# A graph network of four message-passing layers: layer 0's fill on ScalarE's queue and a merge lag of four groups; small operands of the last edge stages in PSUM

## The chip, the cores and the metric

One core of a Trainium2 chip runs the whole network in one launch. The metric is device time in microseconds (us). The engines are TensorE (PE), VectorE (DVE), ScalarE (ACT), GpSimd (POOL) and SyncE (SP). Rows name instructions by line of the kernel, as L494.

## The reference

Node features x are 100000 x 32, with 25000 edges (src, dst). Each of four layers adds to x a convolution of h = relu(layernorm(x)). Cut to what matters:

```
layer 0: alpha = leaky(x_root[src] @ a1 + msg @ a2)         # msg: spline convolution of h[dst], 25 taps
         softmax of alpha over the edges with equal src, then segment_sum(msg * att, src)
         x = x + sum + h @ root_weight + bias
layer 1: x = x + maximum(segment_max(mlp(h[src], h[dst], edge_attr), dst), h)
layer 2: x = x + relu(segment_sum(gate * msg, dst) + h[src[last_e]] @ W)      # nodes with an edge in
layer 3: hc = relu(gcn_conv(h, W, b));  e = (hc[src] - hc[dst]) ** 2
         x = x + tanh(segment_sum(e, src) / max(count, 1))
```

## The kernel before

Edges lie as 128 partitions x 196 columns (T). A group is 4 columns (G), 512 edges; there are 49 groups (NG). Every stage walks over the 49 groups. Rows of nodes are fetched and stored by indirect DMAs issued by POOL, one per column: line 485 gathers x (8 per group, two sides), L494 reads and L499 writes the softmax state (4 each per group), L1788, L1937 and L1939 gather in the last edge stages, and L1251 adds a column's sums to a table in memory (4 per group).

**Layer 0** (`first_layer`). The table `softmax` holds for each node four slots of 32 sums, a denominator and a maximum. It is filled with an empty state by one DMA of 53 MB on SyncE's queue (L441), issued behind the loads of edges and weights and ahead of the three writes of the transposed keys (L445). SyncE then waits until these are stored (`s_kt`) and in a loop per group loads the group's keys, spread to all partitions, and clears a piece of the table `maxes` (`keys_and_clears`, L449 ff). There are two key buffers.

VectorE's body for group g weighs the four columns of g (`weigh`: the product of TensorE's 25 taps per output in PSUM with the edge's coefficients, L725, and a sum, L733), compares the group's keys with each other (L765), begins the layernorm of g + 1, finishes the softmax inside the group g - 1, and merges the partial result of group g - LAG0 into the state of its nodes: `merge` and `merge_end`, once for columns 0 and 1 in the middle of the body and once for columns 2 and 3 at its end. A merge waits for POOL's state reads, and ends in L717, which signals `merged`. The partial results stand in `part`, one buffer for each group of the lag.

POOL gathers x for the first LEAD0 = 16 groups, then waits for the indices and for the fill (`s_zero`). In its loop over groups it waits for the writes of the group before, reads the state of a pair of columns, gathers two columns of x of group g + 16, the same for the other pair; then for each pair waits for `merged`, writes the state and gathers two more columns. The order of state reads and writes must stay, since groups may share nodes.

**The last edge stages.** `conv_edges` and `square_edges` run `gather_and_add` (L1235 ff) on POOL: gathers three groups ahead, then the four adds of the group before. VectorE's body per group compares keys (`equal_keys`, L1218 ff: three kinds of pairs of columns and `same`), normalizes, scales and adds a bias. Between the groups it works off a third of a chunk of all nodes (`AllNodes`, 33 chunks of 3072 nodes, 16 of them in conv_edges), which reads the tables of layers 0 to 2 and stores x after layer 2. Its small operands (`share`, `total`, `rstd`, bias) and the keys lie in SBUF; big intermediates are borrowed from tables no longer used, with names H and kept in the rows. TensorE and ScalarE serve both.

Of the kernel before, what the change touches and what calls it, by code (L numbers as in the profile page):

```python
# [6 lines left out]
ALU = mybir.AluOpType  # L7
# [38 lines left out]
LAG0 = 2  # L46
LEAD0 = 16
# [243 lines left out]
def first_layer(nc, t, M):  # L291

    with ExitStack() as ctx:
# [53 lines left out]
        part = [sb(f"part{u}", [P, G, W]) for u in range(2)]  # L347
# [40 lines left out]
        def _(sp):  # L388
# [38 lines left out]
            for i in range(2):  # L427
# [30 lines left out]
        def _(pool):  # L458
# [42 lines left out]

            pool.wait_ge(s_node, 16 * 2 * PARTS)
# [25 lines left out]
        def _(act):  # L528
# [4 lines left out]
            def body(g, u, i):  # L533
# [9 lines left out]
                if live(g - 1):  # L543
                    act.wait_ge(sums_ready, g)
                    nc.scalar.activation(part[1 - u][:, :, 0:F + 1], psV[:, :, :], ACT.Copy).then_inc(part_ready, 1)
# [11 lines left out]

            norm.square(act, 0)
# [64 lines left out]
        def _(dve):  # L623
            s = Steps(dve, s_set)
# [74 lines left out]
            def merge(pair, g, v):  # L699
                mine = part[v][:, 2 * pair:2 * pair + 2, :]  # L700
# [9 lines left out]
            def merge_end(pair, g, v):  # L710
                mine = part[v][:, 2 * pair:2 * pair + 2, :]
# [23 lines left out]
            def body(g, u, i):  # L735
# [5 lines left out]
                if live(g - 1):  # L741
# [3 lines left out]
                    s.done(nc.vector.reduce_max(part[1 - u][:, :, MAX], masked[:, :, :], AX.X))  # L745
                    s.sync()
                    nc.vector.tensor_tensor(less[:, :], alpha[:, :], part[1 - u][:, :, MAX], ALU.subtract).then_inc(less_ready, 1)
# [5 lines left out]
                if live(g - LAG0):  # L753
                    merge(0, g - LAG0, u)
                if live(g + 1):
                    norm.sum_squares(dve, g + 1)
                if live(g - LAG0):
                    merge_end(0, g - LAG0, u)
# [19 lines left out]
                if live(g - LAG0):  # L778
                    merge(1, g - LAG0, u)
                    merge_end(1, g - LAG0, u)  # L780

            nc.vector.sem_inc(keys_free, 2)
# [434 lines left out]
def equal_keys(nc, M, name, g, rows, same, cross):  # L1217

    mine = M.key[name][:, cols(g)]
# [51 lines left out]
def third_layer(nc, t, M):  # L1271
    with ExitStack() as ctx:
# [151 lines left out]
        def _(dve):  # L1424
# [30 lines left out]
            def body(g, u, i):  # L1455
# [26 lines left out]
                equal_keys(nc, M, "dst", g, keys[:, u, :, :], same, cross).then_inc(keys_free, 1)  # L1482
# [28 lines left out]
class AllNodes:  # L1511
# [3 lines left out]
    def __init__(self, nc, t, M, sb, ps, sem, first, count):  # L1515
# [25 lines left out]
        self.gaps, self.fade, self.dens, self.share = (sb(k, [P, KB, SLOTS]) for k in ("n_gaps", "n_fade", "n_dens", "n_share"))  # L1541
        self.den1 = sb("n_den1", [P, KB])
        self.total, self.ssq, self.root, self.rstd = (sb(k, [P, KB]) for k in ("n_total", "n_ssq", "n_root", "n_rstd"))
# [605 lines left out]
```

## Time and profile before

| what | value |
| --- | --- |
| median of 3 runs | 4898.0 us (4897.74 to 4898.02) |
| profiled execution | 4901.7 us |
| its span | 4899.9 us |
| PE busy | 2088.3 us (43%) |
| DVE busy | 3371.7 us (69%) |
| ACT busy | 1204.7 us (25%) |
| POOL busy | 3596.3 us (73%) |
| granted TensorE clock, mean | 0.61 |

Busy time is that of instructions on the engine; issuing a DMA on SP or ACT is not counted, but POOL's indirect DMAs are its instructions, and busy. Layer 0 lies from 0 to about 1149, layer 1 to about 2250, layer 2 to about 3150, conv_edges to about 3850, square_edges to about 4775, and the last pass over the nodes behind it.

### The profile page before, as it was taken

How to read it: one execution, taken by the hardware profiler on the slowest of the kernel's cores; microseconds unless marked ns; L12 is line 12 of the kernel's file. 1: busy time of each engine (PE TensorE's matmuls, PEld its weight loads, DVE VectorE, ACT ScalarE, POOL GpSimd, SP SyncE). 2: the span in 40 equal slices, each digit the busy share in tenths (PEclk: the TensorE clock that was granted, in tenths of full speed). 3: DMA queues.
4: the chain of work that ended last, by engine and by line, in shares of the span. 5: the costliest groups of instructions: out<-in, count | busy, mean ns of one | idle time of the engine just before them, and what ended most of it. 6: DMA issues, size and time to landing. Idle time of an engine off the chain costs nothing. (4 is left out here: it accounts for less than half of the span.)

```text
span 4899.9 us, 35296 instructions
## 1 busy us (share of the span) xinstructions
PE 2088.3 (43%) x7610; PEld 1477.2 (30%) x7610; DVE 3371.7 (69%) x9504; ACT 1204.7 (25%) x2584; POOL 3596.3 (73%) x3174
## 2 busy tenths in 40 slices
PE   1366656672222122224766666444444243333330
PEld 0133323331111111112444444344443233333320
DVE  3477777884555655556777777588888577777775
ACT  0122222331222222221222222222222122222222
POOL 7577777545777777776777777677777688888865
PEclk7677787875555555555667776655555555555555
DMA  7622222222333333332333333355555354455548
GB/s 300 248 80 80 79 78 79 78 85 72 100 93 98 101 89 101 100 89 54 64 64 65 65 65 64 67 139 139 139 140 137 79 125 101 104 120 113 112 92 331
DMA packets 396081, 530.44 MB, mean 108 GB/s; under 512 B 248681, under 2 KB 281498, under 8 KB 381146
## 3 DMA queue, kind: packets, MB, share of 16 engines
q1 hardware_dynamic: 108746, 283.12, 17.1%
q0 software_dynamic: 166208, 97.04, 15.4%
q10 hardware_dynamic: 120912, 148.02, 9.4%
q8 instruction: 61, 1.00, 0.1%
q14 instruction: 154, 1.26, 0.1%
HBM read 337.20 MB, written 190.72 MB: 108 GB/s over the span
## 5 line engine op out<-in xcount | busy, mean ns | idle before, releaser
L1251 POOL DMA_INDIRECT sums<-e_part,sum_at x392 | 631.8, 1612 | 166.3 <-issue 114.3
L1229 PE MATMUL e_psV<-e_V,e_same 128*128 128x33 f32 x1176 | 313.6, 357 | 369.7 <-ACT e_part L1966 324.1
L1385 PE MATMUL e_psB<-e_WB,e_hT 128*128 128x512 f32 x392 | 321.3, 916 | 238.6 <-DVE e_prod L1449 238.5
L1229 PEld LDWEIGHTS e_psV<-e_V,e_same 128*128 128x128 f32 x1176 | 271.4, 281 | 435.3 <-issue 322.8
L287 PE MATMUL e_psT<-ident,e_h 128*128 128x128 f32 x294 | 105.1, 425 | 670.2 <-ACT e_h L1802 309.0
L1231 PE MATMUL e_psV<-e_V,e_cross 128*128 128x33 f32 x1764 | 390.1, 356 | 0.0
L586 PE MATMUL e_psX<-e_WB,e_hT 128*128 128x425 f32 x392 | 261.1, 759 | 257.7 <-DVE e_prod L725 234.5
L1251 POOL DMA_INDIRECT square_sums<-e_part,square_at x196 | 315.8, 1611 | 72.7 <-issue 58.5
L287 PE MATMUL e_psT<-ident,H 128*128 128x128 f32 x98 | 33.7, 447 | 772.0 <-ACT H L280 772.0
L1231 PEld LDWEIGHTS e_psV<-e_V,e_cross 128*128 128x128 f32 x1764 | 357.3, 281 | 0.0
L499 POOL DMA_INDIRECT softmax<-e_new,softmax_at x196 | 193.7, 988 | 181.0 <-DVE e_new L717 130.5
L894 POOL DMA_INDIRECT maxes<-e_new,max_at x196 | 223.8, 1142 | 93.5 <-issue 66.0
L258 ACT ACTIVATE e_sq<-e_diff 128x256 f32<-128x256 f32 x147 | 61.2, 416 | 928.7 <-DVE e_diff L253 928.7
L287 PEld LDWEIGHTS e_psT<-ident,e_h 128*128 128x128 f32 x294 | 53.7, 202 | 738.9 <-ACT e_h L1802 313.4
L1788 POOL DMA_INDIRECT e_R<-sums,src_half x196 | 209.7, 1070 | 78.4 <-issue 54.3
L989 DVE TENSOR_TENSOR e_new<-e_old,kept 128x66 f32<-128x66 f32 x98 | 22.6, 231 | 348.3 <-DMA e_old<-maxes,max_at 348.3
L1937 POOL DMA_INDIRECT e_CS<-sums,src_half x196 | 209.6, 1069 | 69.0 <-issue 47.8
L1344 POOL DMA_INDIRECT e_MX<-maxes,node_src x196 | 199.6, 1018 | 72.3 <-issue 49.7
L287 PEld LDWEIGHTS e_psT<-ident,H 128*128 128x128 f32 x98 | 14.2, 205 | 785.5 <-ACT H L280 785.5
L883 POOL DMA_INDIRECT e_ST<-softmax,node_src x196 | 196.5, 1003 | 65.1 <-issue 59.2
L889 POOL DMA_INDIRECT e_old<-maxes,max_at x196 | 191.8, 979 | 70.5 <-issue 58.9
L1939 POOL DMA_INDIRECT e_RD<-sums,node_dst x196 | 199.7, 1019 | 59.7 <-issue 59.7
(308 smaller groups left out, 7882.6 us busy)
## 6 DMA issues: line engine op xcount, KB each, us to landing
H<-softmax ACTq DMA_DIRECT2D x33, 1632.0 KB, 9.2
softmax<-H SPq DMA_DIRECT2D x1, 53312.0 KB, 144.7
e_nA<-maxes ACTq DMA_DIRECT2D x33, 1584.0 KB, 8.9
maxes<-zeros SPq DMA_DIRECT2D x49, 1056.0 KB, 6.1
sums<-zeros SPq DMA_DIRECT2D x49, 528.0 KB, 5.2
e_keys<-keyT_src SPq DMA_DIRECT2D x98, 256.0 KB, 3.6
e_keys<-keyT_dst SPq DMA_DIRECT2D x98, 256.0 KB, 3.6
d_S<-square_sums SPq DMA_DIRECT2D x17, 792.0 KB, 8.6
```

Source lines behind the costliest of these rows:

```text
L287: last = self.nc.tensor.transpose(psT[:, n, :], rows.rearrange("p a f -> p (a f)"), self.M.ident[:, :])
L586: nc.tensor.matmul(psX[j % 2][0][:, 0:cut], hT[:, 1, :], w[:, 0:cut], start=True, stop=True)
L883: nc.gpsimd.indirect_dma_start(out=ST[u][:, j, :, :].rearrange("p k w -> p (k w)"), out_offset=None, in_=M.softmax, in_offset=rows_at(M.no ...
L894: nc.gpsimd.indirect_dma_start(out=slots(M.maxes, SLOTS), out_offset=rows_at(M.max_at, G * g + j), in_=new[j // 2][:, j % 2, :], in_offset ...
L1229: last = nc.tensor.matmul(psV[:, j, :], same[:, j, :], V[:, j, 0:width], start=True, stop=j == G - 1)
L1231: last = nc.tensor.matmul(psV[:, j, :], cross[:, CROSSED.index((j, k)), :], V[:, k, 0:width], start=False, stop=k == G - 1)
L1251: nc.gpsimd.indirect_dma_start(out=sums, out_offset=rows_at(at, G * g + j), in_=part[g % 2][:, j, :], in_offset=None, compute_op=ALU.add). ...
L1344: return nc.gpsimd.indirect_dma_start(out=MX[u][:, j, :, :].rearrange("p k w -> p (k w)"), out_offset=None, in_=M.maxes, in_offset=rows_at ...
L1385: nc.tensor.matmul(psB[j % 2][:, :, :].rearrange("p f b -> p (f b)"), hT[:, 0, :], WB2[:, j, :, :].rearrange("p f b -> p (f b)"), start=Tr ...
L1788: return nc.gpsimd.indirect_dma_start(out=R[u][:, j, :], out_offset=None, in_=slots(M.sums, 2), in_offset=rows_at(M.src_half[0], G * g + j))
L1937: return nc.gpsimd.indirect_dma_start(out=CS[u][:, j, :], out_offset=None, in_=slots(M.sums, 2), in_offset=rows_at(M.src_half[1], G * g + j))
L1939: return nc.gpsimd.indirect_dma_start(out=RD[u][:, j - G, :, :].rearrange("p k w -> p (k w)"), out_offset=None, in_=M.sums, in_offset=rows ...
```

## The change

It touches layer 0 and the last two edge stages. In layer 0 the fill is issued by ScalarE, after the weights, the stored keys and the first two key loads have landed; the merge lags by four groups with four `part` buffers; 20 groups of x are gathered ahead, and the others are spread evenly over 43 groups; the loop on POOL reads the state of the next group's pair right behind the write of this one's; the clears of `maxes` lag by ten groups; `keys_free` is raised at the start of VectorE's program instead of behind its setup.

```diff
-LAG0 = 2
-LEAD0 = 16
+LAG0 = 4
+LEAD0 = 20
+CLEAR_LAG = 10
...
-        part = [sb(f"part{u}", [P, G, W]) for u in range(2)]
+        part = [sb(f"part{u}", [P, G, W]) for u in range(LAG0)]
...
-            sp.wait_ge(s_empty, 1)
-            sp.dma_start(M.softmax.rearrange("(p a r) w -> p a (r w)", p=P, a=NT // P // CR),
-                         along(empty_rows[:, :, :, :].rearrange("p r k w -> p (r k w)"), NT // P // CR)).then_inc(s_zero, 16)
...
             def keys_and_clears(g, u, i):
-                sp.wait_ge(keys_free, g + 1)
-                sp.nop(nofuse=True)
-                spread_keys(sp, M, "src", keys, u, g, keys_in)
-                clear_rows(sp, M, (M.maxes,), g, cleared)
-
-            each_group(keys_and_clears)
+                if live(g):
+                    sp.wait_ge(keys_free, g + 1)
+                    sp.nop(nofuse=True)
+                    spread_keys(sp, M, "src", keys, u, g, keys_in)
+                if live(g - CLEAR_LAG):
+                    clear_rows(sp, M, (M.maxes,), g - CLEAR_LAG, cleared)
+
+            each_group(keys_and_clears, extra=CLEAR_LAG)
...
+            later = [(g, j) for g in range(LEAD0, NG) for j in range(2 * G)]
+            spread = NG - LAG0 - 2
+            place = [0]
+
+            def ahead(g, k):
+
+                until = min(len(later), len(later) * (4 * g + k + 1) // (4 * spread))
+                for h, j in later[place[0]:until]:
+                    if j == 0:
+                        start_x(h)
+                    gather_x(h, (j,))
+                place[0] = until
...
+            for n in range(2):
+                gather_state(0, (2 * n, 2 * n + 1))
             for g in range(NG):
-                more = g + LEAD0 < NG
-                ahead = lambda a, b: gather_x(g + LEAD0, range(a, b)) if more else None
-                if more:
-                    start_x(g + LEAD0)
-                for n in range(2):
-                    wait(pool, state_out[2 * n], 16 * g)
-                    wait(pool, state_out[2 * n + 1], 16 * g)
-                    pool.nop(nofuse=True)
-                    gather_state(g, (2 * n, 2 * n + 1))
-                    ahead(2 * n, 2 * n + 2)
                 for n in range(2):
                     pool.wait_ge(merged, 2 * g + n + 1)
                     pool.nop(nofuse=True)
                     scatter_state(g, (2 * n, 2 * n + 1))
-                    ahead(4 + 2 * n, 6 + 2 * n)
+                    ahead(g, 2 * n)
+                    ahead(g, 2 * n + 1)
+                    if live(g + 1):
+                        pool.wait_ge(state_out[2 * n], 16 * g + 16)
+                        pool.wait_ge(state_out[2 * n + 1], 16 * g + 16)
+                        pool.nop(nofuse=True)
+                        gather_state(g + 1, (2 * n, 2 * n + 1))
...
+            act.wait_ge(s_empty, 1)
+            act.wait_ge(s_w, 16 * n_weights[0])
+            act.wait_ge(s_kt, 48)
+            for u in range(2):
+                act.wait_ge(keys_in[u], 16)
+            act.nop(nofuse=True)
+            act.dma_start(M.softmax.rearrange("(p a r) w -> p a (r w)", p=P, a=NT // P // CR),
+                          along(empty_rows[:, :, :, :].rearrange("p r k w -> p (r k w)"), NT // P // CR)).then_inc(s_zero, 16)
```

In the last edge stages the small operands of `AllNodes` (share, total, the second rstd, the bias), the stage's keys, `dinv` and `b3row` lie in one PSUM bank, `n_small`. Bias, keys and b3row are copied there at the start; share, total, rstd and dinv are written there by their instructions. The instructions are the same in number and shape but for the copies.

```diff
+        small = ps("n_small", [P, KB * SLOTS + 2 * KB + 2 * F + T + 2 * G])
+        self.share = small[:, 0:KB * SLOTS].rearrange("p (k q) -> p k q", q=SLOTS)
+        self.total = small[:, KB * SLOTS:KB * SLOTS + KB]
+        self.rstd = small[:, KB * SLOTS + KB:KB * SLOTS + 2 * KB]
+        lo = KB * SLOTS + 2 * KB
+        self.bias0, self.b3row = small[:, lo:lo + F], small[:, lo + F:lo + 2 * F]
+        self.key, self.dinv = small[:, lo + 2 * F:lo + 2 * F + T], small[:, lo + 2 * F + T:]
...
-                equal_keys(nc, M, "dst", g, keys[:, u, :, :], same[g % 2], cross[g % 2]).then_inc(keys_free, 1)
+                equal_keys(nc, nodes.key, g, keys[:, u, :, :], same[g % 2], cross[g % 2]).then_inc(keys_free, 1)
...
-                s.done(nc.vector.tensor_tensor(scaled[:, :, :], both[:, :, :], rep(dinv[:, :], F), ALU.mult))
-                s.sync()
-                nc.vector.tensor_tensor(biased[:, :, :], scaled[:, :, :], along(M.b3row[:, :], 2 * G), ALU.add).then_inc(biased_ready, 1)
+                s.done(nc.vector.tensor_tensor(scaled[:, :, :], both[:, :, :], rep(nodes.dinv, F), ALU.mult))
+                s.sync()
+                nc.vector.tensor_tensor(biased[:, :, :], scaled[:, :, :], along(nodes.b3row, 2 * G), ALU.add).then_inc(biased_ready, 1)
```

## Rows read from the trace of the kernel before

**Rows 1.** The page's slices: busy tenths of POOL in 40 slices.

```profile
POOL 7577777545777777776777777677777688888865
```

**Rows 2.** Windows: span, length, busy us (count) per engine, clock, DMA, GB/s.

```profile
900.00:1146.00 246.00, 148.51 (x436) 81.87 (x436) 193.69 (x509) 75.25 (x181) 116.23 (x119) 0.79 0.22 69
3190.00:3850.00 660.00, 304.76 (x1348) 268.93 (x1348) 556.57 (x1411) 171.44 (x443) 503.12 (x368) 0.53 0.55 130
3854.00:4775.00 921.00, 346.64 (x1433) 307.26 (x1433) 686.08 (x1783) 227.79 (x579) 725.12 (x588) 0.51 0.50 112
```

**Rows 3.** Timeline of SyncE's queue: start us, us to issue, what.

```profile
34.89 0.60 SPq L441 DMA_DIRECT2D softmax<-H  x1
35.54 117.17 SPq L445 DMA_DIRECT2D keyT_src<-H  x1
...
180.83 0.34 SPq L227 DMA_DIRECT2D e_keys<-keyT_src  x1
```

**Rows 4.** DMA issues of the page: count, KB each, median us to landing.

```profile
softmax<-H SPq DMA_DIRECT2D x1, 53312.0 KB, 144.7
...
e_keys<-keyT_src SPq DMA_DIRECT2D x98, 256.0 KB, 3.6
...
e_old<-softmax,softmax_at POOLq DMA_INDIRECT x196, 2.4
```

**Rows 5.** Timeline of DVE: start us, us, what, [idle before <-releaser].

```profile
184.27 0.69 DVE L765 TENSOR_TENSOR e_same<-e_keys,key_src 128x512 f32<-128x512 f32 x1 [119.26 <-DMA e_keys<-keyT_src]
...
198.46 0.68 DVE L765 TENSOR_TENSOR e_same<-e_keys,key_src 128x512 f32<-128x512 f32 x1
...
994.38 0.68 DVE L765 TENSOR_TENSOR e_same<-e_keys,key_src 128x512 f32<-128x512 f32 x1
...
1011.74 0.68 DVE L765 TENSOR_TENSOR e_same<-e_keys,key_src 128x512 f32<-128x512 f32 x1
```

**Rows 6.** Timeline of POOL, in layer 0.

```profile
182.05 0.95 POOL L494 DMA_INDIRECT e_old<-softmax,softmax_at  x1 [0.31 <-issue]
...
211.08 1.00 POOL L499 DMA_INDIRECT softmax<-e_new,softmax_at  x1 [19.02 <-DVE e_new L717]
...
245.84 0.95 POOL L494 DMA_INDIRECT e_old<-softmax,softmax_at  x1 [0.30 <-issue]
...
266.21 0.95 POOL L494 DMA_INDIRECT e_old<-softmax,softmax_at  x1 [0.30 <-issue]
...
1000.33 0.97 POOL L499 DMA_INDIRECT softmax<-e_new,softmax_at  x1 [6.56 <-DVE e_new L717]
```

**Rows 7.** Timeline, the end of layer 0 and the next layer's first gather.

```profile
1119.24 0.23 DVE L717 TENSOR_TENSOR e_new<-e_kept,e_added 128x66 f32<-128x66 f32 x1
...
1141.49 0.23 DVE L717 TENSOR_TENSOR e_new<-e_kept,e_added 128x66 f32<-128x66 f32 x1
...
1149.10 0.99 POOL L883 DMA_INDIRECT e_ST<-softmax,node_src  x1 [4.22 <-POOLq L293]
```

**Rows 8.** POOL instructions by line: ns min/median/max, first and last start.

```profile
L1251 POOL DMA_INDIRECT square_sums<-e_part,square_at x196: 1542/1575/1893, 3906.3 to 4769.1; - x196
...
L1937 POOL DMA_INDIRECT e_CS<-sums,src_half x196: 940/1036/1336, 3854.0 to 4713.4; - x196
```

**Rows 9.** Groups of POOL in 3190 to 3850: count, busy us, mean ns, idle.

```profile
L1251 POOL DMA_INDIRECT sums<-e_part,sum_at x192 | 313.2, 1631 | 96.8 <-issue 51.7 <-DMA sums<-e_part,sum_at 32.2 <-ACT e_part L1819 10.8
```

**Rows 10.** Timeline of POOL in square_edges.

```profile
4201.60 1.37 POOL L1939 DMA_INDIRECT e_RD<-sums,node_dst  x1 [0.31 <-issue]
...
4219.23 0.94 POOL L1939 DMA_INDIRECT e_RD<-sums,node_dst  x1 [0.30 <-issue]
```

**Rows 11.** Groups of DVE in 4000 to 4700.

```profile
L1631 DVE TENSOR_TENSOR H<-H,e_n_share 128x384 f32<-128x384 f32 x96 | 46.0, 550 | 0.0
...
L1667 DVE TENSOR_TENSOR e_nA<-e_nA 128x384 f32<-128x384 f32 x52 | 25.4, 548 | 0.0
...
L1650 DVE TENSOR_TENSOR kept<-e_n_psR,e_n_rstd 128x384 f32<-128x384 f32 x24 | 12.3, 552 | 1.2
```

More of the change, by code:

```diff
@@ L544, in body @@
                     act.wait_ge(sums_ready, g)
-                    nc.scalar.activation(part[1 - u][:, :, 0:F + 1], psV[:, :, :], ACT.Copy).then_inc(part_ready, 1)
+                    nc.scalar.activation(part[(g - 1) % LAG0][:, :, 0:F + 1], psV[:, :, :], ACT.Copy).then_inc(part_ready, 1)
                 if live(g + 1):
@@ L697, in _, with merge @@
             s = Steps(dve, s_dve)
-            def merge(pair, g, v):
-                mine = part[v][:, 2 * pair:2 * pair + 2, :]
+            def merge(pair, g):
+                mine = part[g % LAG0][:, 2 * pair:2 * pair + 2, :]
                 o, n = old[pair], new[pair]
@@ L708, in merge, with merge_end @@
                 nc.vector.tensor_tensor(gaps[:, 1, :], mine[:, :, MAX], n[:, :, MAX], ALU.subtract).then_inc(gaps_ready, 1)
-            def merge_end(pair, g, v):
-                mine = part[v][:, 2 * pair:2 * pair + 2, :]
+            def merge_end(pair, g):
+                mine = part[g % LAG0][:, 2 * pair:2 * pair + 2, :]
                 o, n = old[pair], new[pair]
@@ L744, in body @@
                     s.sync()
-                    s.done(nc.vector.reduce_max(part[1 - u][:, :, MAX], masked[:, :, :], AX.X))
+                    s.done(nc.vector.reduce_max(part[(g - 1) % LAG0][:, :, MAX], masked[:, :, :], AX.X))
                     s.sync()
-                    nc.vector.tensor_tensor(less[:, :], alpha[:, :], part[1 - u][:, :, MAX], ALU.subtract).then_inc(less_ready, 1)
+                    nc.vector.tensor_tensor(less[:, :], alpha[:, :], part[(g - 1) % LAG0][:, :, MAX], ALU.subtract).then_inc(less_ready, 1)
                 if live(g):
@@ L753, in body @@
                 if live(g - LAG0):
-                    merge(0, g - LAG0, u)
+                    merge(0, g - LAG0)
                 if live(g + 1):
@@ L778, in body @@
                 if live(g - LAG0):
-                    merge(1, g - LAG0, u)
-                    merge_end(1, g - LAG0, u)
-            nc.vector.sem_inc(keys_free, 2)
+                    merge(1, g - LAG0)
+                    merge_end(1, g - LAG0)
             dve.wait_ge(x_in[0], 16 * 2 * G)
@@ L1214, with equal_keys @@
 CROSSED = ((0, 1), (2, 3), (0, 2), (0, 3), (1, 2), (1, 3))
-def equal_keys(nc, M, name, g, rows, same, cross):
-    mine = M.key[name][:, cols(g)]
+def equal_keys(nc, key, g, rows, same, cross):
+    mine = key[:, cols(g)]
     nc.vector.tensor_tensor(cross[:, 0:2, :], rows.rearrange("p (h two) k -> p two h k", two=2)[:, 0, :, :],
@@ L1481, in body @@
                 wait(dve, sums_ready, g)
-                equal_keys(nc, M, "dst", g, keys[:, u, :, :], same, cross).then_inc(keys_free, 1)
+                equal_keys(nc, M.key["dst"], g, keys[:, u, :, :], same, cross).then_inc(keys_free, 1)
                 weigh(g, u, 3)
@@ L1639, in vector @@
             s.done(self.in_parts(2, lambda b: nc.vector.tensor_tensor(
-                acc[1][:, b, :], X[:, b, :], along(M.bias0[:, :], KB // 2), ALU.add)))
+                acc[1][:, b, :], X[:, b, :], along(self.bias0, KB // 2), ALU.add)))
             s.sync()
@@ L1871, in _ @@
             last.then_inc(ones_ready, 1)
+            s.done(nc.vector.tensor_copy(nodes.key, M.key["dst"][:, :]))
             dve.wait_ge(ones_ready, 1)
@@ L2015, in edges @@
                 s.sync()
-                s.done(nc.vector.tensor_tensor(factor[:, :], norm.rstd[:, :], dinv[:, G:2 * G], ALU.mult))
+                s.done(nc.vector.tensor_tensor(factor[:, :], norm.rstd[:, :], nodes.dinv[:, G:2 * G], ALU.mult))
                 s.sync()
@@ L2032, in _ @@
             last.then_inc(ones_ready, 1)
+            s.done(nc.vector.tensor_copy(nodes.key, M.key["src"][:, :]))
+            s.done(nc.vector.tensor_copy(nodes.b3row, M.b3row[:, :]))
             nc.vector.sem_inc(keys_free, D)
```

20 lines of the change are left out of this document (11 added, 9 removed).

## The prediction

> **What bounds the kernel now.** I read the slices of the page first [rows 1]: POOL is near eight tenths busy almost throughout. A POOL instruction here is an indirect DMA of 0.95 to 1.6 us, and the next starts 0.30 us behind it, so eight tenths is full. The stretches confirm it [rows 2]: in layer 0's tail (900 to 1146) POOL is busy 116 of 246 us and VectorE (DVE) 194; in conv_edges (3190 to 3850) 503 of 660, with 368 pauses of 0.30 us 614; in square_edges (3854 to 4775) 725 of 921, with 588 pauses 902. So the change touches three regimes.
>
> Layer 0 opens with a stall. SyncE issues the fill of softmax at 34.89; the key writes behind it on the same queue take 117.17 us to issue, and the first key load goes out at 180.83 [rows 3]. The fill needs 144.7 us [rows 4]. DVE, busy with group 0 until 65, idles 119.26 us for these keys [rows 5]. POOL fills the time with its 128 x gathers, reads its first state at 182.05, and idles 19.02 us for DVE [rows 6]. From there to group 33 POOL is full: 16 indirect DMAs per group take 266.21 - 245.84 = 20.37 us, 1.273 each [rows 6]. Then the x gathers are used up and DVE sets the pace: 1011.74 - 994.38 = 17.36 us per group, POOL waiting 6.56 us at a time [rows 5, 6]. The first layer is thus POOL-bound, then DVE-bound, and neither engine's slack reaches the other half.
>
> **The change part by part.**
>
> *The fill moves to ScalarE's queue.* SyncE's last weight issue ends at 34.9. Three key writes of some 0.4 us (a key load's issue takes 0.34, [rows 3]) and a landing near 3 give 39; two key loads (3.6 us each to landing, [rows 4]) give 44, when ScalarE issues the fill, 9 us later than before. It ends near 44 + 145 = 189; the keys that now move beside it add at most some 10 us. ScalarE issues no other DMA in this layer, so nothing queues behind it there. Behind its new waits stand all its own instructions, and through them TensorE and DVE; but they end at 44, and DVE gets to its key wait only at 65, so I cost them at 0, and at 5 if each of the three steps before is late. SyncE's other loads don't stand behind the fill any more, and POOL's wait for it is taken up next. DVE goes on from 66 at the rate without merges, 198.46 - 184.27 = 14.2 us per group [rows 5], and reaches the first merge, now in body 4, near 66 + 57 = 123. There it waits for the state rows. If SyncE's key loads were still held until the fill ends, DVE would take up body 2 near 193 and need 2.5 x 14.2 = 36 us: 229, about when the first state arrives anyway (below). So this doubt is worth -1 to +5 us.
>
> The Trainium skill bears on this (DMA: Bandwidth & Descriptors, Issuing engines are not separate DMA queues): DMAs from different engines run on the same 16 engines and interleave. By this the fill gets no faster, only the key loads get a share; the trace's 144.7 us for the fill is what I keep. No row of before has an SP load beside a large ACT store.
>
> *Lead 20 instead of 16.* 32 more gathers come before the first state read: 182.05 + 32 x 1.273 = 222.8. The fill has ended by then (189 to 199), so POOL never waits for it. The first merge ends near 222.8 + 6 = 229.
>
> *Lag 4 and spread gathers.* The remaining 29 x 8 = 232 gathers are spread over 43 groups, 5.4 per group, so POOL issues 13.4 instead of 16 and then 8. At 1.273 that is 17.1 us, just under DVE's 17.36. Does one wait for the other? Behind a merged pair POOL does 2 scatters, 2.7 gathers and 2 state reads, 6.7 x 1.273 = 8.5 us, plus some 0.8 to react; the rows land 2.4 later [rows 4], near +12, and DVE wants them a full 17.36 on. Its other pair comes half a period on, 8.7. So there are 5 us of slack, and I take 17.4. From below the period is POOL's 17.1, from above 18.5 if each of the two hand-overs costs half a microsecond.
>
> Sum: DVE merges group 0 in body 4 and group 44 in body 48, the last with weighing: 229 + 44 x 17.4 = 995. The rest of that body is half a period, 9: 1004. Then four merge-only groups instead of two; two took 1141.49 - 1119.24 = 22.3 [rows 7], so 44.5: 1048. The next layer's first gather comes 1149.10 - 1141.49 = 7.6 later [rows 7]: 1056 against 1149. **Layer 0: -93 us.** Bounds: POOL never idle gives 222.8 + 624 x 1.273 + 7.6 = 1025, -124; a period of 18.5 adds 44 x 1.1 = 48, -45. The clears of maxes, ten groups late, leave 10 x 1056 KB for the end, which at the fill's rate (53312 KB in 144.7) is 29 us, while DVE has 60 to go: nothing, and if they had to wait for the last merge, 29. The fourth part buffer costs nothing in time.
>
> *Small operands in PSUM (conv_edges, square_edges).* No instruction gets shorter: the product with a PSUM input, L1650, takes 552 ns for 384 elements, the one with two SBUF inputs, L1631, 550 [rows 11]. What can change is POOL. A gather takes 0.940 us at best, an add 1.542 [rows 8]. One gather, beside DVE's comparison of keys (two SBUF inputs), took 1.37; one beside a reduce and then a two-input subtraction, 0.94 [rows 10]. The excess over the best: square_edges 725.1 - 392 x 0.940 - 196 x 1.542 = 54.4 us; conv_edges 503.1 - 192 x 1.542 - 176 x 0.940 = 41.6 [rows 2, 8, 9]. Which share goes? In 4000 to 4700, DVE instructions with two SBUF inputs are 26 lines. Ten change (shares, total, rstd, bias, equal_keys, scaled, biased): 201 us, L1631 the largest. Sixteen stay: 204 us, L1667 the first [rows 11]. So half: 27 and 21 us. The bounds are 0 (the excess has another cause) and these. In square_edges POOL is full and gets nearly all; some of the excess lies beside one-input work, so I take 20. In conv_edges POOL has 46 us of idle time, the end of a step that waits for DVE or a landing, so half: 10. The new copies (196 keys, two rows of 32) are four or five DVE instructions below 0.4 us at the start of a stage: under 1 us. **PSUM: -30 us.**
>
> The Trainium skill states the mechanism (SBUF — State Buffer, Who interferes with whom): a Vector instruction with two SBUF inputs contends with a GpSimd instruction that reads SBUF, one with at most one SBUF input does not. Of rows 10 the 1.37 agrees with it; the 0.94, partly beside two-input work, shows that it does not hold every time. The same section also infers that descriptor generation needs the write interface, which tensor_tensor does not take; by that the PSUM part brings nothing, which is the first rival.
>
> **Total.** The profiled execution took 4901.7 us (span 4899.9), 3.7 above the median 4898.0. 4901.7 - 93 - 30 = 4779; less 3.7, **4775**.
>
> **The rivals.**
> - *The PSUM part brings nothing.* The excess of POOL is then memory or queue jitter. For: the 0.94 of [rows 10]. Against: the 1.37 there, and an excess of 54 us in a stage where DVE is busy all along. 4775 + 30 = **4805**.
> - *POOL and DVE trip over each other in layer 0.* Both need 17.1 to 17.4, so jitter on either adds. For: there is no slack in sum. Against: slack of 5 us per hand-over. Period 18.5: 4775 + 48 = **4823**.
> - *The fill or the lag does not pay.* If the first merge came only at 229 and DVE had been held throughout at POOL's old 20.37, nothing is gained in layer 0: 4775 + 93 = **4868**. Against: the gathers per group do fall.
> - *More than forecast*: POOL sets layer 0 at its floor and all excess goes: 4775 - 31 - 18 = **4726**; halfway, 4750, is more likely.
> - *Slower: reading a repeated operand from PSUM is slow.* The changed DVE work is 201 us over 38.7 groups, 5.2 per group, in square_edges and about 4.5 in conv_edges. Were it to double, DVE's busy time alone (686 / 49 and 557 / 49 per group, [rows 2]) would be 14.0 + 5.2 = 19.2 against the 18.8 a group takes now, and 11.4 + 4.5 = 15.9 against 13.5: +20 and +118. 4901.7 - 3.7 - 93 + 138 = **4943**. It outweighs layer 0 once a changed instruction takes some 90% more (conv_edges then 1.9 us per group longer). Against: every row with a PSUM input has the time of its size; but none has the repeated one there.
>
> **How the numbers follow.** Forecast 0.57, no PSUM gain 0.17, hand-overs 0.13, more than forecast 0.07, layer 0 not paying 0.03, slower 0.03. The predicted time is the forecast's. 4745 to 4822 holds the first two and most of the next two. What a measurement can tell from no change is 0.2%, 10 us; only the slower case and an unforeseen tie of gains lie above -10: faster 0.95, same 0.02, slower 0.03.
>
> **What would show it.** Layer 0: DVE busy between 66 and 120, then idle until about 227; L494 first near 223; L765 every 17.4 us; layer 1's first gather near 1056. The fill beginning near 44 and its landing still 145. conv_edges some 650 long and square_edges near 900, POOL's busy time there falling from 725 to some 700, changed DVE lines at their old durations. A layer 0 period above 18, or POOL's busy time unmoved, would make the prediction wrong.

## The result and the profile after

The changed kernel takes 4835.7 us (4835.07 to 4836.53) against 4897.9 for the kernel before in the same comparison: a ratio of 0.9871 [0.986, 0.9883], 62 us. The prediction was 4775, so about half of the forecast gain came. The profiled execution took 4835.1 us, its span is 4833.3.

The page of the changed kernel (its digits are POOL's busy tenths in 40 slices); they answer to [rows 1].

```profile
span 4833.3 us, 35304 instructions
...
POOL 7777777755777777776777777677777677777765
```

POOL starts the layer without the dip of before, and its first digits are still sevens, but two fives follow (slices 9 and 10, 967 to 1208 us): the end of layer 0. By the first POOL instruction of each stage, with the predicted values worked out from the prediction's terms:

| boundary | before | predicted | after |
| --- | --- | --- | --- |
| first state read | 182.0 | 222.8 | 223.5 |
| layer 1's first gather | 1149.1 | 1056 | 1109.9 |
| conv_edges, length | 708.0 | 698 | 709.3 |
| square_edges, first gather to last add | 915.1 | 895 | 889.3 |

The layers between take what they took (layer 1's first gather to conv_edges' first: 1996.9 before, 1993.2 after). The gap is nearly all in layer 0: 39 us gained there instead of 93.

The start of layer 0, timelines of SyncE, ScalarE and POOL in the changed kernel; they answer to [rows 3, 6].

```profile
34.79 0.34 SPq L443 DMA_DIRECT2D keyT_src<-H  x1
...
38.52 1.19 SPq L228 DMA_DIRECT2D e_keys<-keyT_src  x2
...
42.84 0.61 ACTq L575 DMA_DIRECT2D softmax<-H  x1
...
223.54 0.95 POOL L494 DMA_INDIRECT e_old<-softmax,softmax_at  x1 [0.30 <-issue]
...
229.46 1.00 POOL L499 DMA_INDIRECT softmax<-e_new,softmax_at  x1 [1.20 <-DVE e_new L737]
```

The issue of 117 us is gone, the fill starts at 42.84 and lands in 146.3 us, and the first write goes out at 229.5. All of this is as forecast (44, 145, 222.8, 229). DVE's comparisons of keys for the first four groups start every 14.0 us, from 64.5 to 106.5. So the key loads were not held by the fill.

Then the steady part. Comparisons of keys (L785, one a group), and one pause of POOL with what stands before it:

```profile
367.48 0.68 DVE L785 TENSOR_TENSOR e_same<-e_keys,key_src 128x512 f32<-128x512 f32 x1
...
384.35 0.68 DVE L785 TENSOR_TENSOR e_same<-e_keys,key_src 128x512 f32<-128x512 f32 x1
...
403.34 0.68 DVE L785 TENSOR_TENSOR e_same<-e_keys,key_src 128x512 f32<-128x512 f32 x1
```

```profile
514.74 0.99 POOL L499 DMA_INDIRECT softmax<-e_new,softmax_at  x1 [0.31 <-issue]
...
515.24 0.53 SPq L223 DMA_DIRECT2D maxes<-zeros  x1
516.03 0.98 POOL L499 DMA_INDIRECT softmax<-e_new,softmax_at  x1 [0.30 <-issue]
517.32 0.99 POOL L485 DMA_INDIRECT X<-in_x_dram,node_dst  x1 [0.30 <-issue]
518.62 0.97 POOL L485 DMA_INDIRECT X<-in_x_dram,node_dst  x1 [0.30 <-issue]
519.89 0.95 POOL L485 DMA_INDIRECT X<-in_x_dram,node_src  x1 [0.30 <-issue]
522.09 0.95 POOL L494 DMA_INDIRECT e_old<-softmax,softmax_at  x1 [1.25 <-issue]
```

The period is 16.9 in some groups and 19.0 in others; from body 4 (232.3) to body 45 (974.6) it is 742.3 / 41 = 18.10. The clear of `maxes`, 1056 KB, goes out between the two state writes. The next state read, which by the program waits for these writes to land, starts 1.25 us behind the gather instead of 0.30. There are 23 such pauses of 1.0 to 2.6 us ahead of state reads between 375 and 947 (the row calls them "issue", since no engine's event ends them), and none before 375; the first clear goes out at 303. Together these pauses are 37.6 us, 30.7 more than 23 of 0.30. The view by line says how long a write takes to land:

```profile
L499 POOL DMA_INDIRECT softmax<-e_new,softmax_at x196: 966/992/1190, 229.5 to 1099.8; - x196
...
DMA to landing us min/median/max: 2.1/2.2/6.8
```

Taken apart by the clears' own times, the 79 state writes that were under way together with a clear took 3.8 us to land as a median, and the other 117 took 2.2; the longest of 6.8 us stand beside a burst of clears at the end of the layer (below), and before it the longest is 6.0.

In the kernel before a clear went out in each group too (writes landed in 2.1/2.8/5.2 us), but between a pair's writes and its next reads POOL issued six other operations (four gathers, and the other pair's writes or reads). In the changed loop only the two or three gathers lie between.

Three more things at the end of the layer. DVE waits for x twice, the last eleven clears go out in a row, and the merge-only groups are longer. First DVE's waits:

```profile
987.81 0.42 DVE L252 TENSOR_REDUCE e_total<-X 128x8 f32<-128x256 f32 x1 [5.92 <-DMA X<-in_x_dram,node_dst]
...
1015.07 0.42 DVE L252 TENSOR_REDUCE e_total<-X 128x8 f32<-128x256 f32 x1 [10.36 <-DMA X<-in_x_dram,node_dst]
```

The clears, which SyncE issues without a key load between them once the keys are all loaded, and POOL's wait for the write issued at 1023.10:

```profile
1000.99 17.21 SPq L223 DMA_DIRECT2D maxes<-zeros  x11
...
1030.65 0.99 POOL L494 DMA_INDIRECT e_old<-softmax,softmax_at  x1 [6.57 <-DMA softmax<-e_new,softmax_at]
```

The last of them lands at 1033.7. The last three gathers of x, issued from 1006.1 to 1008.6, take 6.4 to 6.7 us to land beside them, so a part of DVE's second wait is theirs.

Then the merge-only groups:

```profile
1072.26 0.99 POOL L494 DMA_INDIRECT e_old<-softmax,softmax_at  x1 [1.98 <-DMA softmax<-e_new,softmax_at]
...
1079.06 0.99 POOL L494 DMA_INDIRECT e_old<-softmax,softmax_at  x1 [1.95 <-DMA softmax<-e_new,softmax_at]
...
1099.80 0.97 POOL L499 DMA_INDIRECT softmax<-e_new,softmax_at  x1 [0.30 <-issue]
1109.88 0.99 POOL L902 DMA_INDIRECT e_ST<-softmax,node_src  x1 [9.12 <-POOLq L294]
```

A pair takes 6.8 us, a group 13.6, against 11.1 before (half of the 22.3 us of two, [rows 7]); in each pair POOL stands 1.95 us for the landing of the write that it has just issued.

The pause of 9.12 us ahead of layer 1 is nearly all one instruction. When a stage ends, POOL's sequencer executes a DRAIN, and all engines go on behind it. The view of that line, first of the kernel before, then of the changed one (its length in ns three times, then its start):

```profile
L293 POOLq DRAIN  x1: 1859/1859/1859, 1146.3 to 1146.3; - x1
```

```profile
L294 POOLq DRAIN  x1: 6759/6759/6759, 1102.2 to 1102.2; - x1
```

So the drain is 4.9 us longer, which is the whole difference of the pauses (9.12 against 4.22 [rows 7]).

### The profile page after: what moved, and what is told of

The parts are those of the page before. It is cut to its first block and busy times, and to the rows that moved or that the text cites. A ratio compares the mean times of both kernels' runs of the same rounds, so it can differ in the third digit from the quotient of the medians.

```text
span 4833.3 us, 35304 instructions
## 1 busy us (share of the span) xinstructions
PE 2080.2 (43%) x7610; PEld 1471.9 (30%) x7610; DVE 3361.1 (70%) x9509; ACT 1204.3 (25%) x2584; POOL 3559.6 (74%) x3174
## 5 line engine op out<-in xcount | busy, mean ns | idle before, releaser
L1270 POOL DMA_INDIRECT sums<-e_part,sum_at x392 | 621.4, 1585 | 182.9 <-issue 111.9
L913 POOL DMA_INDIRECT maxes<-e_new,max_at x196 | 223.5, 1140 | 93.6 <-issue 66.0
L494 POOL DMA_INDIRECT e_old<-softmax,softmax_at x196 | 196.0, 1000 | 114.6 <-issue 78.3
L1816 POOL DMA_INDIRECT e_R<-sums,src_half x196 | 200.8, 1025 | 81.0 <-issue 54.1
L1965 POOL DMA_INDIRECT e_CS<-sums,src_half x196 | 198.0, 1010 | 68.9 <-issue 47.3
L499 POOL DMA_INDIRECT softmax<-e_new,softmax_at x196 | 194.7, 994 | 72.4 <-issue 58.2
L485 POOL DMA_INDIRECT X<-in_x_dram,node_src x196 | 193.8, 989 | 67.5 <-issue 62.1
## 6 DMA issues: line engine op xcount, KB each, us to landing
softmax<-H ACTq DMA_DIRECT2D x1, 53312.0 KB, 146.3
```

The costliest lines, as they stand in the source:

```text
L494: nc.gpsimd.indirect_dma_start(out=old[j // 2][:, j % 2, :], out_offset=None, in_=slots(M.softmax, SLOTS), in_offset=rows_at(M.softmax_at, ...
L913: nc.gpsimd.indirect_dma_start(out=slots(M.maxes, SLOTS), out_offset=rows_at(M.max_at, G * g + j), in_=new[j // 2][:, j % 2, :], in_offset ...
L1270: nc.gpsimd.indirect_dma_start(out=sums, out_offset=rows_at(at, G * g + j), in_=part[g % 2][:, j, :], in_offset=None, compute_op=ALU.add). ...
L1816: return nc.gpsimd.indirect_dma_start(out=R[u][:, j, :], out_offset=None, in_=slots(M.sums, 2), in_offset=rows_at(M.src_half[0], G * g + j))
L1965: return nc.gpsimd.indirect_dma_start(out=CS[u][:, j, :], out_offset=None, in_=slots(M.sums, 2), in_offset=rows_at(M.src_half[1], G * g + j))
```

## The experiments

All times stand beside the kernel before, run on the same chip: 4898.7 for e1 to e4, 4899.2 for e5 to e8, 4901.2 for e9 to e12. The ratios are to it; a difference between two variants is one of their medians, and where the kernel before differs between them (by up to 3.3 us) the stages of the traces decide. "Last write" is the last L499 of layer 0 (its line moves by a few in variants).

**e1: all clears behind the last merge.**

```diff
-                if live(g - CLEAR_LAG):
-                    clear_rows(sp, M, (M.maxes,), g - CLEAR_LAG, cleared)
...
+            sp.wait_ge(merged, 2 * NG)
+            sp.nop(nofuse=True)
+            for g in range(NG):
+                clear_rows(sp, M, (M.maxes,), g, cleared)
```

> The changed kernel with all 49 clears of maxes behind layer 0's last merge instead of one per group beside the merges. Theory C (a clear, 6 us on all DMA engines, makes the state writes land late, and POOL waits for them ahead of the next state read): within layer 0 the key comparison comes every 16.9 to 17.2 us also after group 12, POOL's pauses ahead of the state reads shrink from 1.2-2.5 us to 0.3, and the last merge comes 30 to 40 us sooner than in the changed kernel (1097). Theory R (POOL and VectorE trip over each other with no DMA's help): the period stays near 18.2 and the last merge at 1097. By both the clears at the end, 53 MB at 370 GB/s, add some 140 us, so that the total is near 4940 by C and 4975 by R; what counts is the time inside the layer.

Measured: 4917.4, ratio 1.0039 [1.0025, 1.0054]. The last write moved from 1099.8 to 1060.0, and the 49 clears then took 130 us until layer 1's first gather at 1190.2. The period fell from 18.10 to 17.25. So the clears cost 40 us where they stood (41 x 0.85 = 35 in the period, the rest at the end of the layer), by delaying state writes, though no engine waits for a clear. The total is below both expectations; the test lies in the period and the last write, and both came close to theory C.

**e2: each clear waits until the last writes have landed.** SyncE's step g waits until column 1's state writes of the first g - 4 groups have landed; so a clear starts between two bursts of writes.

```diff
                 if live(g - CLEAR_LAG):
+                    sp.wait_ge(state_out[1], 16 * min(g - 4, NG))
+                    sp.nop(nofuse=True)
                     clear_rows(sp, M, (M.maxes,), g - CLEAR_LAG, cleared)
```

> The changed kernel; each clear of maxes also waits until column 1's state write of a group has landed, half a period behind the key load, so that it is over before the next write's landing is asked for. Theory C: the collisions go, period near 17.1, total 4800 to 4812 (24 to 35 us below the changed kernel's 4835.7). Theory R: nothing changes, 4835 within 5.

Measured: 4804.5, ratio 0.9807 [0.9791, 0.9824]: 31 us below the changed kernel, by one wait more on SyncE. The period is 17.25, as in e1. Timeline of SyncE and POOL in e2 (lines are two further on):

```profile
489.74 0.99 POOL L501 DMA_INDIRECT softmax<-e_new,softmax_at  x1 [0.30 <-issue]
491.04 0.99 POOL L501 DMA_INDIRECT softmax<-e_new,softmax_at  x1 [0.30 <-issue]
492.33 0.99 POOL L487 DMA_INDIRECT X<-in_x_dram,node_src  x1 [0.30 <-issue]
493.30 0.53 SPq L223 DMA_DIRECT2D maxes<-zeros  x1
...
496.15 0.95 POOL L496 DMA_INDIRECT e_old<-softmax,softmax_at  x1 [0.30 <-issue]
...
1060.22 0.97 POOL L501 DMA_INDIRECT softmax<-e_new,softmax_at  x1 [0.30 <-issue]
1077.91 0.99 POOL L904 DMA_INDIRECT e_ST<-softmax,node_src  x1 [16.72 <-POOLq L294]
```

The write of 491.04 lands at 493.24, the clear goes out behind it, and the read at 496.15 starts on time. POOL has no pause above 0.36 us between 239 and 961. The last clears now go out from 988 to 1065, beside the last writes and behind them: the last clear lands at 1076.8, and layer 1 waits 16.72 us.

**e3: the fill alone.** The kernel before, with the fill on ScalarE's queue and `keys_free` raised early; lag 2, lead 16, the old loop.

> The kernel before with the fill alone moved to ScalarE's queue (behind weights, keys and the first key loads) and keys_free raised early; lag 2, lead 16, POOL's old loop and the old clears. VectorE is two groups ahead when the first state arrives. My theory (the time of layer 0 is POOL's own work plus its idle time): the fill then ends at 189 while POOL's 128 gathers are done at 182, so POOL waits 7 us, but its 19 us of waiting for VectorE behind the first reads goes: -12 us, 4886; with two groups done in advance the part bound by VectorE starts with less to do, but POOL's gathers end only with group 33, so nothing more. Rival (VectorE's head start is worth its two groups of 14 us): 4870.

Measured: 4893.4, ratio 0.9991 [0.9981, 1.0], beside an expected 4886 and a rival's 4870. POOL waited 16 us for the fill (first state read 197.8), and the period stayed 20.37. Layer 1 started at 1140.4, 8.7 us earlier: POOL's stalls for DVE of 19.02 [rows 6] and 3.99 us in the first group went, and the 16.00 for the fill came, which leaves 7. So the 117 us of free queue are worth nearly nothing while POOL is full. What pays in layer 0 is then POOL's evener load, from the longer lead, the spread and the new loop; no run takes these apart.

**e4: the PSUM part alone**, on the kernel before.

> The kernel before with only the small operands and keys of the last edge stages in PSUM. Theory: square_edges is POOL-bound and gets 26 us shorter, conv_edges is bound by VectorE and stays at 708, total 4872 (-26). Rival (conv_edges' 10 us came but was lost by the layer 0 part through another phase of the stages): 4862.

Measured: 4876.8, ratio 0.9958 [0.9941, 0.9975]. square_edges fell from 915.1 to 889.2, conv_edges stayed at 709.8. The part does the same alone as together with the other.

**e5: clears five groups late instead of ten**, on e2 (`CLEAR_LAG = 5`).

> The kernel of e2 with the clears of maxes five groups late instead of ten. In e2 the next layer's first gather waits 16.72 us behind the last state write, against 4.2 before the change, and SyncE's last eleven clears go out only from 988 to 1066. Theory: the five or six clears that stand behind the last write cost it, at 3 us each; one is left, so the pause falls to about 5 us and the time to 4804 - 12 = 4792. Rival: the pause is the landing of the last writes and the change of stage; then nothing moves, 4804. Second rival: clears in the early groups, beside the end of the fill, delay state writes there: above 4796.

Measured: 4795.5, ratio 0.979 [0.9774, 0.9807], 9 us below e2. Layer 1 starts 6.5 us earlier (1071.4), after a pause of 10.90 us, not 5. The last clear has landed at 1062.9 here, before POOL's drain begins at 1063.8, so the clears hold nothing any more; 6.76 us of the pause are the drain, which the expectation did not have.

**e6: POOL's old order in the merge-only groups**, on e5.

```diff
-                for n in range(2):
+                def write(n):
                     pool.wait_ge(merged, 2 * g + n + 1)
...
+
+                def read(n):
                     if live(g + 1):
...
+                if g < NG - LAG0:
+                    for n in range(2):
+                        write(n)
+                        read(n)
+                else:
+                    write(0)
+                    write(1)
+                    read(0)
+                    read(1)
```

> As e5; besides, in the four merge-only groups POOL writes both pairs and only then reads both, as the kernel before did, instead of write, read, write, read. Theory: the 13.6 us per merge-only group (11.1 before) is the order of the loop, since the write of the second pair stands behind a wait for the landing of the first; 4 x 2.5 = 10 us go: 4782. Rival: a chain of write, landing, read, landing and merge sets it in either order: 4792.

Measured: 4789.4, ratio 0.9779 [0.9763, 0.9795]. Layer 1 starts at 1061.6, 9.8 us earlier, as expected for four groups; 3 to 4 of these are lost in later stages, which is the scatter between profiled executions of equal stages (square_edges here 891.3).

**e7: x spread over 41 groups instead of 43**, on e6.

> As e6; besides, the x gathers are spread over 41 groups instead of 43. The changed kernel and e2 both have two stalls of DVE for x near the end, 14 to 16 us together. Theory: the spread ends too late and DVE has slack to give; the stalls go while POOL issues 13.66 instead of 13.4 operations per group, at 1.25 us 17.07 us against DVE's 16.85, 0.2 x 41 = 9 us more, so the net is -6: 4776. Rival A: POOL's extra work lies wholly in its idle time: -15, 4767. Rival B: POOL is at its limit and what is taken from the end is paid before: 4782.

Measured: 4789.2, ratio 0.9777 [0.976, 0.9793]: nothing. The two long intervals between comparisons, 24.05 and 23.26 us, became 18.06 and 16.83, but the period over bodies 4 to 45 rose from 17.16 to 17.55, 16 us. Rival B holds: POOL is at its limit in the steady part, and a gather taken from the end is paid before it.

**e8: merge lag 2**, on e5 (`LAG0 = 2`, lead 20, x over 43 groups, SyncE's wait `g - 2`, `CLEAR_LAG = 3`).

> As e5 but with a merge lag of two groups (two part buffers), everything else kept, lead 20 and spread 43 too; the clears are shifted to fit. It isolates the lag. Theory: the lag itself only moves two groups' weighing ahead of the first state read; at the end two merge-only groups (13.6 us each) fewer and two full ones (16.9) more under the merges: +6.6, so 4792 + 7 = 4799. Rival: the lag absorbs jitter between POOL and DVE; then the period rises too, by about 1 us per group: above 4835. Second rival: nothing changes, 4792, when the time from first read to last write is POOL's alone.

Measured: 4786.6, ratio 0.9776 [0.976, 0.9792], 9 us below e5 where 7 above was expected. The period is 17.25 with either lag, so the lag absorbs nothing. What I had left out is x: a lag of four has DVE read x two groups further ahead of POOL's loop, and with lag 2 the last intervals are 16.82, 16.82 and 14.39, without stalls. So with the clears out of the way neither the lag of four nor its two extra buffers are needed.

**e9: less DVE work in conv_edges.** Left out: the comparisons between different columns, so equal keys there aren't added up (their products stay and use zeros, written once at the start).

```diff
-                equal_keys(nc, nodes.key, g, keys[:, u, :, :], same[g % 2], cross[g % 2]).then_inc(keys_free, 1)
+                nc.vector.tensor_tensor(same[g % 2][:, :, :], keys[:, u, :, :], rep(nodes.key[:, cols(g)], P),
+                                        ALU.is_equal).then_inc(keys_free, 1)
```

> The changed kernel, but conv_edges leaves out the comparisons between different columns (three DVE instructions of 128x256 a group; the products with them stay and use zeros, so equal keys of different columns are not added up). That is 3 x 0.411 x 49 = 60 us of DVE work with one SBUF input, and nothing of POOL. Theory: conv_edges waits for DVE (DVE never waits for POOL there, while POOL waits 14 us for the partial results and 47 for landings), which is why the 22 us that POOL gained there brought nothing. Then the stage falls from 709 towards POOL's own bound: its 503 busy before, 511 now, plus 372 pauses of 0.30 is 623, and landings; I expect -40 to -55: 4785 +-8. Rival: POOL's chain of adds and landings sets the stage, and its gain was lost in a longer wait for landings: 0 to -5, 4833.

**e10: less POOL work in conv_edges.** Left out: the gather of the fourth column of each group from the fourth group on.

> The changed kernel, but conv_edges gathers only three of the four columns of a group (the fourth keeps the first groups' rows): 46 x 1.32 = 61 us less of POOL's issues in the stage, DVE's work unchanged. Theory (DVE-bound): 0 to -8, 4832. Rival (POOL-bound): -45 to -60, 4783.

Measured: e9 4822.1, ratio 0.9838 [0.9822, 0.9855]; e10 4833.4, ratio 0.9858 [0.9842, 0.9874]. conv_edges took 694.5 in e9 (-15, not -40 to -55) and 707.9 in e10 (-1.4 for 61 us of POOL's issues). So the stage isn't bound by POOL, which settles why its gain was worth nothing there. The 60 us of the expectation for e9 were too many: the three comparisons last 0.41 us each, but overlap, and DVE's busy time in the stage fell by 44 us (582.7 to 538.7). And these weren't on the path one for one either. DVE's waits in 3150 to 3800 (us in total, times, longest), first of the changed kernel, then of e9:

```profile
DVE H L1893 <- PE e_psR L1860: 52.8, 46, 2.5
```

```profile
DVE H L1894 <- PE e_psR L1860: 63.1, 46, 2.5
...
DVE e_ssq L263 <- ACT e_sq L1829: 19.2, 30, 0.7
```

The new waits are 10.3 and 19.2 us, 29.5 of the 44; the other 15 are what the stage gained. A stretch of DVE's timeline in one body, again of both:

```profile
3208.67 0.29 DVE L254 SCALAR_TENSOR_TENSOR e_diff<-X,e_total 128x128 f32<-128x128 f32 x1
3208.88 0.41 DVE L1239 TENSOR_TENSOR e_cross<-e_keys,e_n_small 128x256 f32<-128x256 f32 x1
3209.22 0.74 DVE L1242 TENSOR_TENSOR e_cross<-e_keys,e_n_small 128x256 f32<-128x256 f32 x2
3209.88 0.68 DVE L1243 TENSOR_TENSOR e_same<-e_keys,e_n_small 128x512 f32<-128x512 f32 x1
3210.47 0.28 DVE L263 TENSOR_REDUCE e_ssq<-e_sq 128x4 f32<-128x128 f32 x1
...
3213.30 0.29 DVE L1893 TENSOR_TENSOR H<-e_psR,e_factor 128x128 f32<-128x128 f32 x1 [1.81 <-PE e_psR L1860]
```

```profile
3206.69 0.29 DVE L254 SCALAR_TENSOR_TENSOR e_diff<-X,e_total 128x128 f32<-128x128 f32 x1
3206.90 0.68 DVE L1883 TENSOR_TENSOR e_same<-e_keys,e_n_small 128x512 f32<-128x512 f32 x1
...
3208.31 0.29 DVE L263 TENSOR_REDUCE e_ssq<-e_sq 128x4 f32<-128x128 f32 x1 [0.73 <-ACT e_sq L1829]
...
3211.65 0.29 DVE L1894 TENSOR_TENSOR H<-e_psR,e_factor 128x128 f32<-128x128 f32 x1 [2.31 <-PE e_psR L1860]
```

The comparisons lie between L254, whose result ScalarE squares, and L263, which sums the squares. Without three of them L263 waits 0.73 us for ScalarE and starts 1.62 behind L254 instead of 1.80. Then L1893 waits for TensorE longer than before. So the comparisons mostly cover the path from DVE over ScalarE and TensorE back to DVE within each group. That this chain, with DVE's long pieces of `AllNodes`, sets the stage is read from these lines; no run here shortens the chain itself. By the starts of L1878 the three bodies of a chunk take 9.40, 19.23 and 13.11 us in the changed kernel (9.45, 19.15, 13.08 before the change), and 8.47, 19.35 and 13.01 in e9.

**e11: all of it.** e8 with the tail's order of e6 and x over 45 groups.

> e8 (lag 2, clears behind landed writes) with the tail's order of e6 and x spread over 45 groups instead of 43, so that POOL issues 13.2 operations per group. Theory: from the first state read on POOL is the engine that ends late (its idle time beyond 0.30 us is 40 us, nearly all in the tail), and work moved under the tail is free: the period falls from 17.2 by up to 0.2 x 1.25 = 0.25 us (-10), limited by DVE's 16.85, and two merge-only groups cost 2.5 us less each (-5): 4775. Rival A: x arrives late again, as with lag 4 and 43: 4787. Rival B: DVE sets the period now: only the -5, 4782.

Measured: 4786.4, ratio 0.9763 [0.9746, 0.9779], as e8. The period fell to 17.00 as expected, and two x stalls came back (intervals of 19.91 and 24.08): rival A. Its layer 1 starts at 1060.5, the earliest of all.

**e12: the keys back in SBUF**, on the changed kernel, in both of the last edge stages, the other small operands left in PSUM. The edit in square_edges (conv_edges has the same with "dst"):

```diff
-                equal_keys(nc, nodes.key, g, keys[:, u, :, :], same[g % 2], cross[g % 2]).then_inc(keys_free, 1)
+                equal_keys(nc, M.key["src"], g, keys[:, u, :, :], same[g % 2], cross[g % 2]).then_inc(keys_free, 1)
```

> The changed kernel, but the comparisons of keys in the last two edge stages read their second operand from SBUF again (AllNodes' operands, dinv and b3row stay in PSUM). Theory: the gain of the PSUM part follows the time of DVE instructions that lose a second SBUF input. The comparisons are 66 us in 36 groups of square_edges, of some 187 us changed there: 66/187 x 26 = 9 us come back in square_edges, none in conv_edges: 4845. Rival: what counts is when POOL's operations meet the instruction, and the comparison, in one block of 1.9 us a group, meets few: +0 to +3, 4837. Second rival: it meets nearly all of the gain: +20 or more.

Measured: 4852.9, ratio 0.9897 [0.9881, 0.9914], 17 us above the changed kernel. square_edges took 905.6 (+16.3), conv_edges 709.3 (+0). POOL's groups in 3860 to 4640, first of the changed kernel, then of e12 (count, busy us, mean ns, idle):

```profile
L1270 POOL DMA_INDIRECT square_sums<-e_part,square_at x175 | 275.8, 1576 | 53.4 <-issue 53.4
L1965 POOL DMA_INDIRECT e_CS<-sums,src_half x172 | 174.9, 1017 | 52.4 <-issue 40.9 <-DMA square_sums<-e_part,square_at 11.3 <-ACT e_part L1994 0.3
L1967 POOL DMA_INDIRECT e_RD<-sums,node_dst x175 | 172.4, 985 | 53.3 <-issue 53.0 <-DVE e_between L2056 0.3
```

```profile
L1270 POOL DMA_INDIRECT square_sums<-e_part,square_at x170 | 272.8, 1605 | 51.8 <-issue 51.8
L1967 POOL DMA_INDIRECT e_RD<-sums,node_dst x172 | 177.3, 1031 | 52.4 <-issue 52.4
L1965 POOL DMA_INDIRECT e_CS<-sums,src_half x169 | 175.3, 1037 | 51.5 <-issue 40.8 <-DMA square_sums<-e_part,square_at 9.7 <-ACT e_part L1994 0.9
```

All three kinds of POOL's instructions get longer, by 29, 46 and 20 ns, with nothing changed but where one operand of four DVE instructions in each group lies. POOL's busy time in square_edges went from 725.1 to 699.8 in the changed kernel and back to 716.6 in e12, and the stage from 915.1 to 889.3 and 905.6: it follows POOL's busy time one for one. In conv_edges the same instructions got longer too (gathers 1025 to 1045 ns) and the stage did not. The comparisons are about a third of the changed DVE time and carry 16.3 of the 26 us. The size lies between the two expectations (9, and 20 or more); why a microsecond of them weighs more than one of the others, no run here shows.

## Why the prediction was wrong

**Right:** the start (fill, first read, first write within 1.3 us), the key loads that aren't held, the sign and about the size of square_edges (-20 forecast, -26 came), the unchanged durations of the changed DVE lines, and POOL's busy time in square_edges, 725.1 to 699.8.

**Wrong, layer 0: 54 us.** Forecast and trace are compared at the comparison of body 48 (229 + 44 x 17.4 + about 3 = 998 against 1039.6) and from there to layer 1 (58 against 70):

- *"The clears of maxes ...: nothing."* This step failed most. I had asked only when the clears end, not what they delay. They made the period 18.10 instead of 17.25: 41 x 0.85 = 35 us. e1 and e2 show it from two sides. The burst of eleven at the end cost more: the last three intervals before body 48 are 61.9 in e2 instead of 65.0, and from body 48 to the last write e2 takes 58.3 instead of 60.2. Together 40 us, as e1 has it. The prediction's hand-over slack of 5 us was worked out with a landing of 2.4 us [rows 4] for reads and none at all for the writes: the step "2 scatters, 2.7 gathers and 2 state reads, 6.7 x 1.273 = 8.5 us" has the reads follow at once, while the diff makes them wait for the writes of that pair.
- *"17.4."* Without the clears the period is 17.25, so this term was 0.15 too long: -6 us.
- *The spread over 43 groups.* I took the number of gathers from it, and not when the last rows come: body g reads x of g + 1, and POOL in its loop is four groups behind. The last three intervals are 61.9 without the clears (e2) instead of 52.2: +10. e8 shows that the lag asks for x so early; e11 shows that with a lag of two a spread over 45 groups is too late again.
- *"Then four merge-only groups ..., 44.5."* I took the price per group from the old order of reads and writes [rows 7]. In the new order it is 13.6 a group: +10. e6 gives the 10 back.
- *"The next layer's first gather comes ... 7.6 later."* POOL's drain takes 6.76 us instead of 1.86: +5. The rest of the layer's end was some 5 us shorter than assumed.

40 - 6 + 10 + 10 + 5 - 5 = 54. e6, which has the lag of four but the clears moved and the old order in the tail, starts layer 1 at 1061.6, beside the 1056 of the forecast; there the late x (+10) and the shorter period (17.16, -10) cancel, and the drain's 5 us are what is left. So the nearness is partly luck, but the mechanism, POOL's work spread evenly over DVE's period, was right; what was missing lies mainly in the transfers' order, not in the engines' sums.

The second rival, that POOL and DVE trip over each other at 18.5 us a group, gave 4823 and came nearest to the numbers. Its reason, jitter of two engines of equal load, isn't what happened: the period is 17.25 with the same loads once the clears are out of the way.

**Wrong, conv_edges: 10 us.** *"In conv_edges POOL has 46 us of idle time ... so half."* POOL's busy time fell by 18.7 us (529.8 to 511.1), near the 21 estimated, and the stage by nothing (708.0 to 709.3). [rows 2] leaves both engines idle for part of each group, and I split the difference. e10 shows that POOL wasn't the bound at all: 61 us less of its work moved the stage by 1.4. In the trace of before this could be read off the pace of DVE's bodies, which repeats as 9.4, 19.2 and 13.1 with no wait for POOL.

**What the two inputs from SBUF do.** e12 shows POOL's indirect DMAs getting 20 to 46 ns longer when DVE's comparisons take both inputs from SBUF. The Trainium skill (SBUF — State Buffer, Who interferes with whom) says that a Vector instruction with two SBUF inputs contends with a GpSimd instruction that reads SBUF; the runs agree. The same section of the Trainium skill infers that `tensor_tensor` does not slow descriptor generation, since it takes only the read interface. By that alone the PSUM part would have brought nothing, and e4 takes 26 us off the stage: these GpSimd instructions are indirect DMAs, and they do get longer. Which part of such an instruction is slowed, no run shows.

**Open:** what sets the length of POOL's drain. At the end of layer 0 it took 1.86 us in the kernel before, e3 and e4, and 6.11 to 6.76 in every run with the new loop, with a lag of four or of two. It is worth about 5 us.

## What to carry to other kernels

When a loop is made tighter between a store and the load that waits for it, look at every transfer that shares the path, also those nobody waits for: a 1 MB clear issued between two small stores cost 35 us over 41 groups, and one wait that placed it behind their landing gave 31 of the 40 us in the layer back. When work is shifted by a lag, write down for each consumer what it reads and how far ahead of the producer's loop it then is; and take the price of a tail from its new order, not the old. Before crediting a faster engine in a stage that isn't full, find the engine whose pace the stage has, and take away the other's work as a test.

## What the runs showed of the hardware

- Small indirect writes landed in 2.2 us as a median, and in 3.8 us when a clear of 1056 KB from another queue was under way beside them (changed kernel, 117 and 79 writes); beside eleven clears in a row some took 6.8 us.
- With a 53 MB store issued on ScalarE's queue instead of SyncE's, SyncE's key writes took from 0.34 us to issue instead of 117.17 [rows 3] (they now go out ahead of the store), its key loads behind the store weren't held, and the store still took 146 us; but this alone moved the kernel by 0.1% (e3).
- One SBUF operand less in DVE's comparisons makes POOL's indirect DMAs in square_edges 20 to 46 ns shorter (e12 against the changed kernel), at DVE durations that stay within 10 ns.
- POOL's DRAIN at the end of a stage took between 0.05 and 8.54 us. In three stages it is the same to 0.01 us in both kernels and all variants: 8.54 behind layer 1, 5.28 behind layer 2, 6.90 behind conv_edges, but for e10, where 46 gathers fewer in conv_edges gave 4.53.
